# Key projection jobs dealt out over the input tiles of the first stage

**Trace summary.** How to read it: one execution, slowest core, us unless ns; L and a number is a source line. 1 busy time by engine, 2 the same in 40 slices (tenths; PEclk the granted TensorE clock), 3 DMA queues, 4 the chain that set the end, 5 groups by cost and what they waited for, 6 DMA issues and landing times.

```text
span 1253.3 us, 18526 instructions; the slowest of 8 cores (1238.8 to 1253.3 us)
## 1 busy us (share of the span) xinstructions
PE 1107.0 (88%) x5416; PEld 515.0 (41%) x5416; DVE 755.3 (60%) x1685; ACT 526.0 (42%) x982; POOL 165.7 (13%) x285
## 2 busy tenths in 40 slices
PE   0779779889999899899899899899897669999997
PEld 0334334434444444444444444444343224444443
DVE  2544555668768978878878878878876711211211
ACT  1333422446637657556547646656655600000000
POOL 2000000100111121121121121121111002211111
PEclk9999889878888999999999999999998789999999
DMA  9934203494875895796898998996778397985452
GB/s 192 242 108 161 76 9 82 71 194 104 174 157 119 182 191 126 168 185 135 166 180 160 180 180 170 171 188 156 154 145 179 72 280 206 248 260 148 135 168 84
DMA packets 254371, 197.50 MB, mean 158 GB/s; under 512 B 185016, under 2 KB 213816, under 8 KB 252224
## 3 DMA queue, kind: packets, MB, share of 16 engines
q1 hardware_dynamic: 206752, 116.57, 43.0%
q0 software_dynamic: 47520, 79.74, 28.2%
HBM read 131.22 MB, written 41.98 MB: 138 GB/s over the span
## 4 chain that ended last, share of the span: by engine, by line
PE 73%; DVE 9%; DMA 8%; issue 7%; ACT 2%; SPq 0%; POOL 0%; DVEq 0%; ACTq 0%; POOLq 0%
PE ps_t L640 15%; PE ps_j L640 13%; PE ps_s L761 9%; PE ps_t L738 5%; PE ps_s L720 5%; PE ps_s L721 5%; PE ps_j L761 4%; PE ps_t L761 4%; PE ps_s L640 4%; PE ps_j L738 3%; DVE nmx L962 3%; DMA wv<-WV 3%; PE ps_s L626 3%; DMA wf<-WF 1%; DMA pt<-es 1%
## 5 line engine op out<-in xcount | busy, mean ns | idle before, releaser
L1077 ACT ACTIVATE es<-ps_s,nmx 128x128 bf16<-128x128 f32 (+15 forms) x128 | 149.1, 1165 | 203.0 <-DVE nmx L962 194.2
L962 DVE TENSOR_REDUCE nmx<-ps_s 128x1 f32<-128x128 f32 (+15 forms) x128 | 165.0, 1289 | 70.9 <-PE ps_s L723 70.6
L1065 ACT ACTIVATE eg<-kpb,nmg,qp 128x128 bf16<-128x128 bf16 (+14 forms) x120 | 148.7, 1239 | 79.7 <-DVE es L978 79.4
L720 PE MATMUL ps_s<-kT,qT 128*128 128x512 bf16 (+2 forms) x320 | 119.7, 374 | 46.6 <-ACT es L1077 44.7
L640 PE MATMUL ps_t<-xnT,qf 128*128 128x512 bf16 x512 | 122.0, 394 | 6.1 <-DMA qf<-tern 6.1
L640 PE MATMUL ps_j<-xnT,qf 128*128 128x512 bf16 x512 | 121.8, 393 | 0.0
L721 PE MATMUL ps_s<-kT,qT 128*128 128x512 bf16 (+2 forms) x320 | 117.0, 377 | 0.0
L640 PE MATMUL ps_j<-xnT,wq 128*128 128x512 bf16 x480 | 114.2, 394 | 0.0
L640 PE MATMUL ps_t<-xnT,wq 128*128 128x512 bf16 x480 | 114.0, 393 | 0.0
L978 DVE TENSOR_TENSOR es<-es,eg 128x128 bf16<-128x128 bf16 (+15 forms) x128 | 92.9, 725 | 13.7 <-DVE es L976 0.5
L989 DVE TENSOR_TENSOR yb<-ps_s,yb 128x512 f32<-128x512 f32 x32 | 20.0, 684 | 122.3 <-PE ps_s L761 120.8
(11 more groups left out here) (161 smaller groups left out, 1645.5 us busy)
## 6 DMA issues: line engine op xcount, KB each, us to landing
xt<-X SPq DMA_DIRECT2D x16, 1024.0 KB, 9.3
wf<-WF POOLq DMA_DIRECT2D x32, 512.0 KB, 7.1
xy<-XT SPq DMA_DIRECT2D x64, 256.0 KB, 5.0
y_dram<-xy POOLq DMA_DIRECT2D x64, 256.0 KB, 4.3
yb<-y_dram SPq DMA_DIRECT2D x64, 256.0 KB, 5.3
OUTT<-yb POOLq DMA_DIRECT2D x64, 256.0 KB, 2.9
cs<-CS SPq DMA_DIRECT2D x36, 256.0 KB, 4.3
wq<-WQ POOLq DMA_DIRECT2D x32, 256.0 KB, 8.1
```

Source lines behind the costliest of these rows:

```text
L720: pe.matmul(o, q0, kT[:, k0:k0 + w], start=True, stop=False)
L962: ve.reduce_max(nmx[s % 2][:], ps_s[:, b0:b0 + (s % NT + 1) * 128], AX.X, negate=True).then_inc(v_mx, 1)
L1065: ac.activation(e[:, 0:kl - 128], kpb[h % 2][:, 0:kl - 128], AF.Exp, bias=nmg[:, s:s + 1], scale=qp[:, s:s + 1], accum_out=sm[:, 2:3])
L1077: ac.activation(es[s % 3][:, 0:kl], ps_s[:, b0:b0 + kl], AF.Exp, bias=nmx[s % 2][:], accum_out=sm[:, 0:1]).then_inc(a_es, 1)
```

**Old kernel.**

| what | before |
|---|---|
| time, median of 2 runs | 1268.79 us (1264.78 to 1272.81) |
| time of the profiled execution | 1254.87 us |
| span of the profiled execution, slowest core (core 3) | 1253.3 us |
| spans of the eight cores | 1238.8 to 1253.3 us |
| TensorE busy, over the span | 1107.0 us (88%) |
| VectorE busy, over the span | 755.3 us (60%) |
| ScalarE busy, over the span | 526.0 us (42%) |
| mean granted TensorE clock, core 3 | 0.938 |

**Computes.**

```python
xn = _layernorm(x)                       # per token
q, k, v = xn @ Wq, xn @ Wk, xn @ Wv      # 8 query heads, 2 key/value heads of 256
q, k = rope(q), rope(k)
p   = softmax(causal(q @ k.T / 16))      # per head
geo = softmax(causal(qp[:, None] * kp))  # qp, kp: first 3 features of q, k on 8 directions
att = ((1 - s) * p + s * geo) @ v        # s: one number per head
out = x + att @ Wo + xn @ ternary(W).T + bias
```

**Modification.** In the job list and in the programs of TensorE, ScalarE and VectorE, the four K jobs of block b are no longer in a row behind tile 4b + 4's transposes and the V job before it; one of them is placed beside each of tiles 4b + 4 to 4b + 7. The four of the last block stay in a row at the end. ScalarE's copies and VectorE's RoPE of a pair are dealt out likewise, and one load of the cos/sin tables is issued one tile later. No instruction is added or removed.

```diff
 for _tt in range(NT + 1):
     if _tt >= 1:
         _job(("V", _tt - 1), "v")
-        if _tt % 4 == 0:
-            for _m in range(4):
-                _job(("K", _tt // 4 - 1, _m), "a")
+    if 4 <= _tt < NT:
+        _job(("K", _tt // 4 - 1, _tt % 4), "a")
+for _m in range(4):
+    _job(("K", 3, _m), "a")
...
# SyncE
-                if tt in (3, 4, 11, 15):
-                    load_cs((3, 4, 11, 15).index(tt))
+                if tt in (3, 4, 12, 15):
+                    load_cs((3, 4, 12, 15).index(tt))
...
# TensorE
                 if tt >= 1:
                     v_job_(tt - 1)
-                    if tt % 4 == 0:
-                        for mth in range(4):
-                            k_job(tt // 4 - 1, mth)
+
+                if 4 <= tt < NT:
+                    k_job(tt // 4 - 1, tt % 4)
+            for mth in range(4):
+                k_job(3, mth)
...
# VectorE
                 if 2 <= tt <= NT + 1:
                     v_copy(tt - 2)
-                if tt >= 3 and (tt - 3) % 4 == 3:
-                    for kv in range(2):
-                        rope(("k", (tt - 3) // 4, kv))
+                if 7 <= tt < NT + 2 and tt % 2 == 1:
+                    rope(("k", (tt - 7) // 4, (tt - 7) % 4 // 2))
                 if 14 <= tt < 18:
                     ternary(0, tt - 14)
+            for kv in range(2):
+                rope(("k", 3, kv))
...
# ScalarE
-                if tt >= 2 and (tt - 2) % 4 == 3:
-                    for mth in range(4):
-                        pair_copy(("k", (tt - 2) // 4, mth // 2), mth % 2)
+                if 5 <= tt <= NT:
+                    pair_copy(("k", (tt - 1) // 4 - 1, (tt - 1) % 4 // 2), (tt - 1) % 2)
+            for mth in range(4):
+                pair_copy(("k", 3, mth // 2), mth % 2)
```

**Predicted.** The prediction took the stretch to be bound by TensorE and the gaps the work order leaves on it: 32.5 us lost, less 3.5 us for late tiles, saves 29 us, so 1268.8 - 29 = 1240 us, range 1229 to 1253 us.

**Outcome.** Change in run time: -2.9%.

| what | before | with the change |
|---|---|---|
| median time | 1265.23 us (10 runs) | 1231.55 us (11 runs) |
| ratio of the times | 1 | 0.9713 (95% interval 0.9676 to 0.9749) |
| spans of the profiled execution, eight cores | 1238.8 to 1253.3 us, mean 1245.8 | 1205.6 to 1234.0 us, mean 1215.8 |
| first key matmul starts, mean of the cores | 61.0 us | 61.2 us |
| last value matmul of tile 15 starts, mean of the cores | 187.2 us (183.8 to 190.5) | 155.0 us (151.5 to 158.8) |

What follows compares the result with a forecast made beforehand.

Steps and rivals of the forecast that it cites:

- the gaps behind the rows of key jobs lie on the path and go almost whole: TensorE, tile 4's transposes to tile 15's value job: gaps on the path, 32.5 us in all, should go almost whole.
- the sum of TensorE's work in it: Tile 4's transposes to tile 15's value job: full-clock work 12 x 7.79 + 3.45 = 96.9 us, where 129.4 us pass.
- VectorE's 5.2 us a tile fit under TensorE's 7.8 us: With a key job beside every tile, VectorE's 5.2 us a tile fits under TensorE's 7.8 us, statistics running under matmuls.
- 3 to 4 us are lost to tiles whose input or RoPE comes late: In the changed stretch, an estimated 3 to 4 us left for late input or RoPE, taken off the 32.5 us.
- 32.5 us are lost before, so that 29 us go and 1240 us are left: Idle time and slow clock behind rows of key jobs: 32.5 - 3.5 = 29 us saved, 1268.8 - 29 = 1240 us.
- VectorE and TensorE come in series and the stretch takes 159.5 us: In-order waits add 5.2 to 7.8 us a tile: stretch 30 us longer, kernel 1299 us; slower by over 2% 0.04.
- The slow clock: Behind each row of four key jobs the clock falls to 0.74; with idle time it makes up the 32.5 us.

**Why the prediction was right in its mechanism and too small in its size.**

The main cause of the measured gain: the idle time that the rows of four key jobs left on TensorE, once for each of three blocks, is gone, because a key job beside every tile gives VectorE and ScalarE the time for the next tile: on each of the eight cores ten tiles, from the transposes of tile 5 to those of tile 15, take 78.0 us for 77.9 us of TensorE's work. Before, they took 101.2 to 102.4 us for 71.0 us of work (eight key jobs lay among them, and ten with the change). In the mean of the eight cores the first stage ends its last value job 32.2 us earlier, and the rest of the kernel takes as long as before (medians 1058.0 and 1058.7 us). The two parts of the gap were told apart by moving them one at a time (mean start of the last value matmul):

| | RoPE in a clump between the tiles | RoPE where VectorE has room |
|---|---|---|
| key jobs in rows of four | 187.2 us (before) | 171.1 us |
| key jobs beside every tile | 158.4 us | 155.0 us (the change) |

Moving RoPE alone brings 16.1 us, dealing out the key jobs alone 28.8 us, both 32.2 us. Dealing out the key jobs is thus the cause that suffices nearly alone; it also hides most of what the clump of RoPE costs (two clumps of 4.6 us lie in that run's stage and three in the kernel before). The start of the first key job, which scatters from core to core, does not enter the ten tiles from tile 5 to tile 15. What they take above TensorE's work in them is 30.2 to 31.4 us before, 15.4 to 16.1 us with RoPE moved alone, 3.3 us with the key jobs dealt out alone, 5.4 us with the key jobs in rows of two and RoPE dealt out, and 0.1 us with the change, on all eight cores.

- That the gaps behind the rows of key jobs lie on the path and go almost whole: right. On the slowest profiled core the stretch from tile 4's transposes to the end of tile 15's value job went from 129.4 to 99.0 us; the sum of TensorE's work in it was forecast as 96.9 us, and 1.8 us of the difference is the wait for Wk in front of the first key job.
- That VectorE's 5.2 us a tile fit under TensorE's 7.8 us: right. The tiles come every 7.80 us, and VectorE is busy 52.52 us in ten of them. How much room there is was shown by the run with the key jobs dealt out and both RoPEs together, 4.6 us at once: one such clump cost 1.8 us, and the stage, with two of them, lost 3.4 us.
- That 3 to 4 us are lost to tiles whose input or RoPE comes late: this is the step that failed, a term that was mis-sized. No tile came late on any core (the 78.0 us for ten tiles). From the first key matmul to the start of the last value matmul, the mean over the cores is 155.0 - 61.2 = 93.8 us, where the work is 12 x 3.45 + 12 x 3.45 + 11 x 0.89 - 0.38 = 92.2 us: 1.6 us in all. Of these, 1.4 us are the first key job itself: on five cores, after waits of 3.6 to 5.1 us for Wk, it took 5.0 to 6.6 us instead of 3.6 (on core 7 the granted clock was 0.55 from 62 to 66 us).
- That 32.5 us are lost before, so that 29 us go and 1240 us are left: too little. The 32.5 us were read off one core; from the first key matmul on, the mean over the cores before is 187.2 - 61.0 = 126.2 us, which is 34.0 us above the same work. So this stretch gave 34.0 - 1.6 = 32.4 us, and the median came out at 1231.55 us. By the ratio the gain is 36 us, with 32 to 41 in the interval; the two medians differ by 33.7 us, and the mean span of the eight cores in the profiled executions by 30.0 us. The stage's gain lies at the lower end of that interval, and the rest of the kernel shows none; whether the 4 us between them are more than the scatter of the slowest of eight cores stays open.
- That VectorE and TensorE come in series and the stretch takes 159.5 us: did not come, since the statistics of a tile run under the key job of the tile before. What the in-order lists can do was seen with rows of two: 16.67 us for two tiles instead of 15.60.
- The slow clock: in the kernel before, the three tiles after a row took 15.02 us of TensorE's busy time for 3 x 4.34 = 13.0 us of work, at a mean granted clock of 0.85 (between the levels of 1.2 and 2.4 GHz, after a pause of 7.12 us); with the change it is 1.00 over the whole stretch on core 3. These 2 us a block are part of the gap and went with it; no run took them away alone. The Trainium skill says in "TensorE: Matmul & The Clock Gate", Part 1, that the slow level is the default and that activity releases it. This case's trace agrees: the transposes of tile 7 took 1.86 us after that pause, and those of tile 6, after a pause of 0.91 us, 1.05 us.

The Trainium skill's page "Perfetto Trace Analysis" says, under "Optimization Strategy", that where a kernel has several regimes with different most-contended engines, "performance may be improved by interleaving those regimes". This case comes near it: with the rows, TensorE was busy for all of a row's 13.81 us and VectorE for 3.76 us; in the 23.11 us that followed VectorE was busy 13.74 us, close to TensorE's 15.02 us. Interleaved, the block takes 31.2 us instead of 41.4 us.

**What to carry to other kernels.**

When a bottleneck engine is idle in part of a loop, look at what the other in-order engines did just before: if they stood idle behind a long run of work of the bottleneck engine, deal that run out so that each iteration has enough of it to cover the others' chain. The gain can be read off ahead of time as the period of the loop less the bottleneck's own work in it (here 41.4 - 31.2 = 10.2 us for each of three blocks, 30.6 us beside the 32.2 measured), and it may be taken nearly whole if the busiest of the others has clearly less work per iteration and its longest piece fits too. Test a suspected piece in the chain (here RoPE) apart from the order of the work: moving it alone brought half of the gain, although with the key jobs dealt out the clump costs only 3.4 us.

**What the runs showed of the hardware.**

In all five kernels the first key matmul starts at 60.5 to 61.2 us in the mean of the cores. With the change it waits for Wk on every core: the loads of Wk, issued at 4.7 to 6.9 us on core 3, take up to 53.1 us to land while input tiles and the other weights are loaded too. The loads of the tile `wk` in the change, on that core:

```profile
DMA to landing us min/median/max: 39.8/43.1/53.1
```

What is gained behind that point does not move it. None of the five kernels differs in the jobs ahead of it or in the order of the weight loads, so no run here shows what another order there would bring.
